# Placing a fused attention kernel's side steps in the odd slots of each cycle only

**Trace summary.** How to read it: one execution, slowest core, us unless ns; L and a number is a source line. 1 busy time by engine, 2 the same in 40 slices (tenths; PEclk the granted TensorE clock), 3 DMA queues, 4 the chain that set the end, 5 groups by cost and what they waited for, 6 DMA issues and landing times. The chain is left out here.

```text
span 732.6 us, 16229 instructions
## 1 busy us (share of the span) xinstructions
PE 600.7 (82%) x6711; PEld 331.9 (45%) x6711; DVE 363.2 (50%) x1076; ACT 501.6 (68%) x605; POOL 20.9 (3%) x31
## 2 busy tenths in 40 slices
PE   0578896889988998699787987899988999778755
PEld 0254452456634564245433444455643556334334
DVE  8571262267523765346626474157541675213355
ACT  0156786775699567888766985775687756898821
POOL 7000000000000000000000000000000000000000
PEclk9997998999999999989989998899999999999975
DMA  2283224000320030120301003000300012100000
GB/s 51 70 259 104 49 81 141 1 2 19 119 62 2 1 137 30 27 80 2 137 20 51 30 1 141 9 1 2 135 33 2 2 57 80 34 2 1 2 7 7
DMA packets 29885, 36.47 MB, mean 50 GB/s; under 512 B 10376, under 2 KB 26342, under 8 KB 29798
## 3 DMA queue, kind: packets, MB, share of 16 engines
q1 hardware_dynamic: 29222, 33.66, 13.9%
q0 software_dynamic: 576, 1.57, 0.6%
HBM read 6.77 MB, written 0.52 MB: 10 GB/s over the span
## 5 line engine op out<-in xcount | busy, mean ns | idle before, releaser
L736 ACT ACTIVATE probs<-score_ps 128x1536 f32<-128x1536 f32 (+1 forms) x448 | 432.1, 1012 | 125.0 <-PE score_ps L1245 112.0
L1276 PE MATMUL acc<-probs,vo 128*9 128x256 f32 (+1 forms) x3328 | 231.0, 394 | 19.8 <-ACT probs L736 11.0
L1245 PE MATMUL score_ps<-qo,ko 32*128 32x256 f32 (+1 forms) x1664 | 108.7, 336 | 41.1 <-ACT probs L736 31.9
L1276 PEld LDWEIGHTS acc<-probs,vo 128*9 128x9 f32 (+1 forms) x3328 | 72.9, 91 | 114.1 <-issue 40.6
L1245 PEld LDWEIGHTS score_ps<-qo,ko 32*128 32x128 f32 (+1 forms) x1664 | 64.2, 187 | 112.8 <-ACT probs L736 76.4
L1443 PE MATMUL spare<-xT,w13T 128*128 128x256 f32 x256 | 71.8, 404 | 5.1 <-DVE y L1045 3.2
L963 DVE STREAM_TRANSPOSE turned<-acc 128x512 f32<-128x512 f32 x24 | 17.2, 717 | 103.4 <-PE acc L1276 98.9
L1443 PEld LDWEIGHTS spare<-xT,w13T 128*128 128x128 f32 x256 | 43.5, 189 | 27.1 <-issue 9.0
L1047 DVE SCALAR_TENSOR_TENSOR y<-spare,combine,y 128x128 f32<-128x128 f32 x112 | 34.0, 346 | 22.0 <-PE spare L1469 14.4
L1448 PE MATMUL spare<-w2T,hidT 128*128 128x128 f32 x256 | 36.4, 285 | 2.0 <-DVE hidT L1177 1.8
L789 ACT ACTIVATE q_sign<-spare 128x512 f32<-128x512 f32 x32 | 19.0, 595 | 26.2 <-PE spare L1443 26.2
(11 more groups left out here) (181 smaller groups left out, 532.2 us busy)
## 6 DMA issues: line engine op xcount, KB each, us to landing
ko<-kp_cross SPq DMA_DIRECT2D x24, 800.5 KB, 5.5
raw<-in_L_ffn_w_weight SPq DMA_DIRECT2D x12, 256.0 KB, 3.4
qo<-qp_cross SPq DMA_DIRECT2D x24, 128.0 KB, 2.1
cx<-in_ctx SPq DMA_DIRECT2D x4, 384.0 KB
qo_self<-qp_self SPq DMA_DIRECT2D x12, 128.0 KB, 2.3
ko_self<-kp_self POOLq DMA_DIRECT2D x12, 128.0 KB, 2.6
qo<-zeros SPq DMA_DIRECT2D x8, 128.0 KB, 2.1
xs<-in_x SPq DMA_DIRECT2D x4, 128.0 KB, 2.6
```

The source lines that it names most:

```text
L736: act.activation(dst, src, ACT.Exp, scale=SCALE).then_inc(probs_ready, 1)
L1245: mm = pe.matmul(score_ps[0:keys, at:at + nq], k_op[rows, PAIR * g + n, kt * P:kt * P + keys], q_op[rows, PAIR * g + n, q0:T], start=(n == ...
L1276: mm = pe.matmul(acc[32 * i:32 * i + D + 1, T * n + q0:T * n + T], v_op[0:keys, kt, h, :], probs[0:keys, k % PROBS, at:at + nq], start=(kt ...
```

**Timings so far.**

| what | value |
| --- | --- |
| time, median of 3 runs | 736.51 us (734.78 to 737.4) |
| the profiled execution's own time | 734.63 us |
| its span | 732.6 us |
| mean granted TensorE clock | 0.939 |
| PE (matmul) busy | 600.7 us (82%) |
| PEld (weight load) busy | 331.9 us (45%) |
| ACT (ScalarE) busy | 501.6 us (68%) |
| DVE (VectorE) busy | 363.2 us (50%) |
| POOL busy | 20.9 us (3%) |

**Computes.**

```python
# layer 0: causal self attention plus cross attention, one projection
y = softmax(causal(q @ k.T * scale)) @ v + softmax(qc @ kc.T * scale) @ vc
x = x + tanh(g_xattn[0]) * (y @ Wp + bp)
# 8 experts of 256, grouped top 2, computed densely
act = silu(gate) * up * combine
x = x + tanh(g_ffn[0]) * einsum('tei,ehi->th', act, w2)
# layer 1: cross attention with weights of its own
x = x + tanh(g_xattn[1]) * (softmax(q @ k.T * scale) @ v @ Wo + bo)
# 8 experts of 64, top 2, and a shared expert
x = x + tanh(g_ffn[1]) * (sum_e gate_e * (gelu(x @ W1 + b1) @ W2 + b2) + shared(x))
```

**Modification.** The index of the slot that a side step is put in gets its lowest bit set. A step that stood behind unit 2k (TensorE's score cycle, ScalarE's wide exponential) stands behind unit 2k+1 (TensorE's value cycle, ScalarE's narrow exponential), ahead of those that stood there. The order of the side steps among themselves stays.

```diff
     if F == 0:
         first = SELF_UNITS - 1
         for i, step in enumerate(FIRST_REST):
-            slots[i * first // len(FIRST_REST)].append((PROLOGUE, step))
+            slots[i * first // len(FIRST_REST) | 1].append((PROLOGUE, step))
     places = sum(kind not in UNPLACED for kind, _ in steps)
     room = n - first - (TAIL if F < PHASES - 1 else 0)
     at = 0
     for step in steps:
-        slots[first + min(at, places - 1) * room // places].append((F, step))
+        slots[first + min(at, places - 1) * room // places | 1].append((F, step))
         at += step[0] not in UNPLACED
     return slots
```

**Effect.** New time over old: 1.0102, so slower.

| | before | after |
| --- | --- | --- |
| time, median of 4 runs each | 735.84 us (734.78 to 737.4) | 742.04 us (741.09 to 747.4) |
| ratio to before, 95% interval | | 1.0102 [1.0063, 1.0142] |
| the profiled execution's own time, its span | 734.63, 732.6 us | 741.09, 739.0 us |
| PE, ACT, DVE busy | 600.7, 501.6, 363.2 us | 597.3, 503.3, 363.0 us |
| mean granted TensorE clock | 0.939 | 0.924 |

A forecast was written before the change was run, and what follows sets the result against it. TensorE was taken to bound the expert stretches, ScalarE's two exponentials a cycle (2.02 us) the rest. From 736.5 us, 6 us lost and 4 us won gave 738.5 us, with 8 chances in 10 of 730 to 745 us.

The forecast's parts named there:

- slower by over 0.3%: Outcome for the whole kernel's time, given chance 0.40, against 0.32 for within 0.3% and 0.28 for faster by over 0.3%.
- What is lost: Dependent steps of one cycle lose the 0.98 us value cycle between them: 8.8 us at most, counted as 6.
- Expert 7 behind up 7: Expert 7 waits for VectorE's multiply, 688 ns, or about 0.9 us with handoffs, twice.
- count behind bound: Count, back to back with bound, loses about 1 us, twice.
- up 4 behind gate 4: Up 4, back to back with gate 4, loses about 0.5 us, four times.
- the projection behind the transpose: The projection after the transpose of x waits for a copy, about 0.6 us by estimate, five times.
- two steps of one cycle that depend on each other: Such steps had a 0.98 us value cycle between them on TensorE and would now stand back to back.
- neither TensorE's nor ScalarE's limit moves: TensorE's work between score cycles and ScalarE's between wide exponentials stay the same, so time changes only by waits.
- What is won: On TensorE, 1 of 11.0 us of value waits for exponentials and all 3.2 us of gate/up waits: 4 us.
- The strongest way to the other side: Most value waits lie on the path and new stalls fall in idle time: about 725.5 us; half gives 731 us.

**Why the kernel became slower, and where the prediction was right and wrong.**

The change made the kernel 1.02% slower (742.04 against 735.84 us). TensorE makes scores and values in turn; side steps stood behind either, in the even slot behind the scores and in the odd slot behind the values, and now all stand behind the values. The main cause: this takes a value cycle of TensorE (0.98 us) out from between a side step of the even slot and a later one of the odd slot. Where VectorE needs nearly that whole distance to hand back a bank or a result, TensorE now waits in its own order, and the next scores with it. In the trace five kinds of cycles, told by the side steps in them, grew by 12.1 us together (gate, up and expert are the three matmul steps of one of the eight experts):

- expert 2 with up 3: from 3.56 to 4.67 us twice, and to 4.56 us twice;
- expert 3 with up 4: from 4.44 to 5.18 us, four times;
- up 7 with expert 7: from 3.73 to 4.53 us, twice;
- the transpose of x with the cross queries' projection: from 2.41 to 3.07 us, twice;
- bound with count: from 2.74 to 3.78 us, twice.

With the even steps of just 16 of the 224 cycles back between scores and values the kernel took 733.08 us, 0.998 [0.9953, 1.0008] of before: the loss was gone, with the even steps of 145 other cycles still moved.

Point by point:

- The direction and the time. Forecast were 738.5 us in a range of 730 to 745 us, with "slower by over 0.3%" the likeliest of the three at 0.40. Measured were 742.04 us, slower. The net was 6.2 us where 2 us were forecast. That the time still lies in the range is in part luck: both terms were too small, the loss (12.1 us against 6 us) and the gain (about 6 us against 4 us), and the gain came from elsewhere.
- "What is lost" was that steps of one cycle which depend on each other lose the value cycle between them: 8.8 us at most, counted as 6 us. The mechanism was right, the sum too small. Only expert 7's price had a row behind it (the multiply of 688 ns); the others were plain estimates, and came out near. Expert 7 behind up 7 was put at 0.9 us twice and costs 0.80 us twice; count behind bound 1 us twice, and costs 1.04 us twice; up 4 behind gate 4 at 0.5 us four times, and costs 0.74 us four times; the projection behind the transpose at 0.6 us five times, and costs 0.66 us, but only twice: in the other three the cycles' changes are not such a stall or are lost in other waits.
- The step that failed is the list of "two steps of one cycle that depend on each other": it left out the largest term, 4.2 us. The matmul side steps write two spare PSUM banks in turn. Up 3 does not use gate 3's result; it needs gate 3's bank, two matmul steps back, and VectorE works off up 2's multiply, the 2.9 us of a key split (its work on the next phase's keys), and only then gate 3's multiply. Up 2 (even) and up 3 (odd) had two value cycles between them and now have one. TensorE waited 1.03 us there. With that key split moved behind gate 3 the cycle fell from 4.67 to 3.38 us and the kernel from 742.04 to 736.41 us. Of that fall 4.2 us are seen in these cycles and the ones behind them. One more stall of the kind was left out: in phase 3 two values steps now stand close, the second waits 0.73 us for ScalarE to read its bank, and the cycle took 6.08 us instead of 5.00 us.
- That neither TensorE's nor ScalarE's limit moves, since each has the same work in a cycle, failed too, to the kernel's advantage. Two side steps back to back take less than two apart: a gate and an up step took 1.06 us each before and 1.93 us together after, and a full cycle with no wait went from 3.54 to 3.34 us. Eighteen cycles lost 0.2 us each.
- "What is won" was put at 4 us: 1 us of the 11.0 us that value cycles waited for exponentials, and 3.2 us of gate and up steps waiting for VectorE. The value waits fell to 0.4 us while the scores' waits for the wide exponential rose from 36.6 to 43.5 us, which fits the prediction that little would come of them. The 3.2 us stayed 2.8 us. The gain that did come, about 6 us (12.1 less 6.2), is 3.6 us of shorter full cycles and 1.0 us at gate 2 in two phases, whose cycle fell from 4.63 to 3.73 us while the one ahead grew by 0.4 us; the rest is spread over many cycles.
- The strongest way to the other side (values waits on the path, 725.5 us) did not come about: those waits went, and the time rose.
- ScalarE's order is not the cause. With ScalarE in its old order and the two other engines changed, the kernel took 745.1 us and the cycle with up 3 the same 4.67 us. With ScalarE alone changed it took 747.03 us, its fastest execution 740.94 us, but that cycle stayed at 3.57 us. What ScalarE loses there is in part another wait (0.5 us in each of six cycles, behind a gate's tanh that now comes late), in part a stretch at a granted clock of 0.50 in the profiled execution; the rest was not followed further.
- The clock (0.939 before, 0.924 after) is not the cause of these stalls either: the granted clock was 1.0 in every cycle of the five kinds, before and after, and the kernel with 16 cycles put back was fast at a mean of 0.919. Elsewhere the clock moved single cycles: one of phase 4 took 3.18 us at a granted clock of 0.50 instead of 2.10 us at 1.0.

What stays open: 1.0 us of the 6.2 us lies in phases 0, 3, 4 and 7, where single cycles differ by more than that from trace to trace. And the whole gain of moving the key split is known only to some microseconds: 5.6 us by the medians, 4.3 us by the ratios to before, with overlapping intervals.

**What to carry to other kernels.**

When steps of in-order engines are regrouped, a sum of work by cycle does not show the loss: list for each step what it takes over, the result and also the buffer (here two steps back), and compare the time of the chain on the other engines with the work that is left between the two. A move that brings all even steps later shortens every distance from an even step to an odd one, and lengthens every one from odd to even; so moving back a single step can open a new wait at its own predecessor (0.77 us here). Put the long jobs of the helping engine behind those that hand back a buffer: that alone took 4.2 us out of eight cycles here.

**What the runs showed of the hardware.**

- Blocks of matmuls of 128-row weights follow each other more closely than they do value or score blocks: two blocks of four 128x256 matmuls took 1.93 us back to back (165.97 to 167.90 us) against 1.06 and 1.07 us when a value block stood between. The trace does not show why; I had expected no difference.
- A long VectorE reduction over 128x1601 values (1.81 us) with its short followers holds up everything behind it in order for 2.9 us, also a multiply whose inputs have long been there; that set the pace of TensorE, although VectorE is busy only 49% of the span.
